# Twelve chained transformer stages on one core: experts summed as they finish, the turns of self-attention in four banks, paired norms by algebra, linear attention in halves, the last cross stage entered in rounds

### What does this kernel compute?

```python
x = x + L0_xattn(ln(x), ctx); x = x + L0_attn(ln(x)); x = x + L0_ffn(ln(x))
x = x + L1_xattn(ln(x), ctx); x = x + L1_attn(ln(x)); x = x + L1_ffn(ln(x))
x = x + L2_xattn(ln(x), ctx); x = x + L2_attn(ln(x)); x = x + L2_ffn(ln(x))
x = x + L3_xattn(ln(x), ctx); x = x + L3_attn(ln(x)); x = x + L3_ffn(ln(x))

# L0_ffn, L2_attn, L2_ffn hold a self-attention of 16 heads over the 128 rows
# experts (E = 8), L0_ffn; L2_ffn and L3_ffn have 512 hidden units each instead of 256
h1 = gelu(einsum('bsd,edf->ebsf', mla_out, w1) + b1)
h2 = einsum('ebsf,efd->ebsd', h1, w2) + b2
return hs + 0.3 * einsum('bse,ebsd->bsd', combine, h2)
# L1_ffn begins: a second norm on the normed x
xn = (x - mean(x)) / sqrt(std(x, ddof=1) + 1e-5)
# L2_ffn begins: layernorm(x, scale, bias) on the normed x
# L3_attn, linear attention with decay, then a squared-relu layer
state = state * dt + gt * (kt[:, None] * vt[None, :]); yt = qt @ state
y = y @ Wproj.T; yn = y * rsqrt(mean(y * y) + eps)
return y + square(max(yn @ Wfc.T, 0)) @ Wcp.T
# L3_ffn: experts silu(x @ gate) * (x @ up) @ down, top 2 of 8
```

### Which lines change?

- Self-attention (three stages): the four groups of turned probabilities go to banks 4, 5, 0 and 1 instead of 4 and 5 by turns; the weighted sums are made in two halves in banks 6 and 7, one read out by ACT, one by DVE; the sums that are divided by are folded first.
- Mixtures of experts: each expert's output is added when its own matmuls are done, not after the last expert; the last experts have banks of their own. l0f takes its output biases by one matmul with the routing weights and loads them as 8x128 instead of spread over 128 partitions; l2f places experts 0 to 3 ahead of the last group's second matmuls.
- l1f and l2f start with two norms in a row; the factors of both are now worked out from one mean and variance.
- l1x begins with 16 instead of 64 matmuls of `keep`.
- l3x starts its scores after the projection of the first pair of heads; the rest of the projections follow inside the first rounds.
- l3a does its projections, products, scan and read-out in two halves of 512 columns; the norm before the squared-relu layer is applied behind it as a factor 1/(mean square + eps), and the turned projection comes from a matmul of its own.

The diff, cut to its core; longer runs of removed and unchanged lines, which stand in the functions above, are left out:

```diff
+TURNED = (4, 5, 0, 1)
...
-            load("l0f_b2", b2rows, dram["l0f_b2"].partition_broadcast(P))
+            load("l0f_b2", b2rows[0:E, 0:P], dram["l0f_b2"].rearrange("(e d) -> e d", d=P))
...
             keep(26, 7)
             for g in range(4):
                 pe.wait_ge(A.sem, A.at((tag, "exp", g)))
-                if g >= 2:
-                    taken(pe, tag, g - 2)
                 for j in range(4):
-                    m = tr(ps[:, 4 + g % 2, j * P:(j + 1) * P], probs[:, 1, (4 * g + j) * P:(4 * g + j + 1) * P])
+                    m = tr(ps[:, TURNED[g], j * P:(j + 1) * P], probs[:, 1, (4 * g + j) * P:(4 * g + j + 1) * P])
                 m.then_inc(T.sem, T.now((tag, "t", g)))
                 if g < 3:
-                    keep((6, 8, 4)[g], 7)
+                    keep((6, 6, 10)[g], 7)
             pe.wait_ge(V.sem, V.at(tag + ".v"))
...
+            for half in range(2):
+                for i, g in enumerate((half, 2 + half)):
+                    taken(pe, tag, g)
+                    for j in range(4):
+                        v = 9 * (4 * g + j)
+                        m = mm(ps[32 * j:32 * j + 32, 6 + half, i * P:(i + 1) * P], vaug[:, v:v + 32],
+                               probsT[:, g, j * P:(j + 1) * P])
+                m.then_inc(T.sem, T.now((tag, "U", half)))
+            for bank, const, name in ((5, "places", ".sums"), (4, "place", ".fold")):
+                for half in range(2):
+                    steps = V if half else A
+                    if bank == 5:
+                        pe.wait_ge(steps.sem, steps.at((tag, "gathered", half)))
+                    for i, g in enumerate((half, 2 + half)):
+                        o = (2 * half + i) * P
+                        m = mm(ps[:, bank, 0:P], at[const][:, 96 - 32 * g:224 - 32 * g], probs[:, 1, o:o + P],
+                               half == i == 0, half == i == 1)
+                m.then_inc(T.sem, T.now(tag + name))
+            keep(10, 2)
...
-            for g in (0, 2):
+            for g in (0, 2, 3):
                 dve.wait_ge(T.sem, T.at((tag, "t", g)))
...
+                nc.vector.tensor_copy(probsT[:, g, :], ps[:, TURNED[g], :]).then_inc(V.sem, V.now((tag, "e", g)))
+            dve.wait_ge(T.sem, T.at((tag, "U", 1)))
+            nc.vector.tensor_copy(probs[:, 1, 2 * P:4 * P], ps[:, 7, 0:2 * P]).then_inc(V.sem, V.now((tag, "gathered", 1)))
+            dve.wait_ge(T.sem, T.at(tag + ".sums"))
+            vl(dve, nc.vector.reciprocal(tA[:, :], ps[:, 5, 0:P]))
             dve.wait_ge(T.sem, T.at(tag + ".fold"))
-            vl(dve, nc.vector.reciprocal(tA[:, :], ps[:, 5, 0:P]))
             nc.vector.tensor_tensor(tB[:, :], ps[:, 4, 0:P], tA[:, :], ALU.mult).then_inc(V.sem, V.now(tag + ".o"))
...
+            act.wait_ge(T.sem, T.at((tag, "t", 1)))
+            nc.scalar.copy(probsT[:, 1, :], ps[:, TURNED[1], :]).then_inc(A.sem, A.now((tag, "e", 1)))
+            act.wait_ge(T.sem, T.at((tag, "U", 0)))
+            nc.scalar.copy(probs[:, 1, 0:2 * P], ps[:, 6, 0:2 * P]).then_inc(A.sem, A.now((tag, "gathered", 0)))
...
+        out_bank = {"l0f": (4, 4, 4, 4, 5, 5, 3, 3), "l2f": (4, 4, 4, 4, 5, 5, 2, 3), "l3f": (4, 4, 4, 4, 5, 5, 6, 7)}
...
+        def moe_tensor(pe, tag, w_in, w_gate, w_out, xT, per, between):
             ng = tag_groups[tag]
-            def made(g):
+            def made(g, j):
                 if w_gate is None:
-                    pe.wait_ge(A.sem, A.at((tag, "a", g)))
-                else:
+                    pe.wait_ge(A.sem, A.at((tag, "a", g, j)))
+                elif j in (0, 3):
                     pe.wait_ge(V.sem, V.at((tag, "g", g)))
...
                     if g >= 2:
-                        made(g - 2)
+                        made(g - 2, 3)
                     for j in range(4):
...
                     m.then_inc(T.sem, T.now((tag, "h", g)))
-                if g == 4 and midway is not None:
-                    midway(pe)
+                if g in between:
+                    between[g](pe)
                 if g:
-                    made(g - 1)
                     for j in range(4):
+                        made(g - 1, j)
                         c = 4 * (g - 1) + j
                         e = c // per
-                        m = mm(ps[:, 4 + e // 4, (e % 4) * P:(e % 4 + 1) * P],
+                        m = mm(expert(tag, e),
...
+                def turn_weights(pe):
+                    pe.wait_ge(V.sem, V.at("l0f.comb"))
+                    tr(ps[0:E, 6, 0:P], s[:, 48:56]).then_inc(T.sem, T.now("l0f.combT"))
+                def weigh_biases(pe):
+                    pe.wait_ge(V.sem, V.at("l0f.combT"))
+                    loaded(pe, "l0f_b2")
+                    mm(ps[:, 7, 0:P], tG[0:E, :], b2rows[0:E, 0:P]).then_inc(T.sem, T.now("l0f.b2"))
+                moe_tensor(pe, tag, at["w_l0f.w1"], None, at["w_l0f.w2"], tD[:, :], 2, {3: turn_weights, 4: weigh_biases})
...
-                mix_vector(dve, tag, s[:, 48:56], xb[:, :])
+                dve.wait_ge(V.sem, V.at("l0f.comb"))
+                dve.wait_ge(T.sem, T.at("l0f.combT"))
+                nc.vector.tensor_copy(tG[0:E, :], ps[0:E, 6, 0:P]).then_inc(V.sem, V.now("l0f.combT"))
+                def group(e):
+                    return 1 if e < 4 else e // 2
+                m = mix_vector(dve, tag, s[:, 48:56], range(5), xb[:, :], group)
+                dve.wait_ge(T.sem, T.at("l0f.b2"))
+                vl(dve, nc.vector.tensor_tensor(xb[:, :], m, ps[:, 7, 0:P], ALU.add))
+                mix_vector(dve, tag, s[:, 48:56], range(5, E), xb[:, :], group)
...
+        def mix_vector(dve, tag, comb, experts, src, group):
+            for e in experts:
+                dve.wait_ge(T.sem, T.at((tag, "o", group(e))))
                 last = e == E - 1
                 dst = xs[:, 1 - x_at[tag], :] if last else (tE, tF)[e % 2][:, :]
-                o = probs[:, 0, e * P:(e + 1) * P] if biases else ps[:, 4 + e // 4, (e % 4) * P:(e % 4 + 1) * P]
-                m = nc.vector.scalar_tensor_tensor(dst, o, comb[:, e:e + 1], src, ALU.mult, ALU.add)
+                m = nc.vector.scalar_tensor_tensor(dst, expert(tag, e), comb[:, e:e + 1], src, ALU.mult, ALU.add)
                 if last:
...
                 src = dst
+            return src
...
-                    keep(64, 0)
+                    keep(16, 0)
...
+                x = xs[:, x_at[tag], :]
+                vl(dve, nc.vector.bn_stats(st[:, :], x))
                 vl(dve, nc.vector.bn_aggr(mv[:, 0:2], st[:, :]))
...
+                nc.vector.tensor_scalar(mv[:, 3:4], mv[:, 1:2], P / (P - 1.0), None, ALU.mult)
+                nc.vector.tensor_scalar(mv[:, 2:3], mv[:, 1:2], EPS, None, ALU.add).then_inc(V.sem, V.now("l1f.var"))
+                dve.wait_ge(G.sem, G.at("l1f.rstd"))
+                nc.vector.tensor_scalar(roots[:, 2:3], roots[:, 1:2], roots[:, 0:1], 1e-5, ALU.mult,
+                                        ALU.add).then_inc(V.sem, V.now("l1f.xx"))
+                vl(dve, nc.vector.tensor_scalar(xn[:, :], x, mv[:, 0:1], roots[:, 0:1], ALU.subtract, ALU.mult))
                 dve.wait_ge(G.sem, G.at("l1f.xx"))
-                nc.vector.tensor_scalar(tA[:, :], xn[:, :], mv[:, 0:1], mv[:, 3:4], ALU.subtract,
-                                        ALU.mult).then_inc(V.sem, V.now("l1f.xh"))
+                nc.vector.tensor_scalar(tA[:, :], xn[:, :], roots[:, 3:4], None, ALU.mult).then_inc(V.sem, V.now("l1f.xh"))
...
+                def place(e):
                     pe.wait_ge(V.sem, V.at(("l2f.perm", e)))
-                    m = mm(ps[:, 6, 0:P], perm[:, e * P:(e + 1) * P], probs[:, 0, e * P:(e + 1) * P], e == 0, e == E - 1)
+                    pe.wait_ge(V.sem, V.at(("l2f.eo", e)))
+                    return mm(ps[:, 6, 0:P], perm[:, e * P:(e + 1) * P], probs[:, 0, e * P:(e + 1) * P], e == 0, e == E - 1)
+                def place_first(pe):
+                    for e in range(4):
+                        place(e)
+                moe_tensor(pe, tag, at["w_l2f.w1"], None, at["w_l2f.w2"], xnT[:, :], 4, {4: rank, 8: place_first})
+                for e in range(4, E):
+                    m = place(e)
...
+                x = xs[:, x_at[tag], :]
+                vl(dve, nc.vector.bn_stats(st[:, :], x))
+                vl(dve, nc.vector.bn_aggr(mv[:, 0:2], st[:, :]))
+                nc.vector.tensor_scalar(mv[:, 2:3], mv[:, 1:2], EPS, None, ALU.add)
+                nc.vector.tensor_scalar(mv[:, 3:4], mv[:, 1:2], 1.0 + EPS, EPS * EPS, ALU.mult,
+                                        ALU.add).then_inc(V.sem, V.now("l2f.var"))
+                dve.wait_ge(G.sem, G.at("l2f.rstd"))
+                vl(dve, nc.vector.tensor_scalar(xn[:, :], x, mv[:, 0:1], roots[:, 1:2], ALU.subtract, ALU.mult))
+                vl(dve, nc.vector.tensor_tensor(tA[:, :], xn[:, :], at["ln1_s"], ALU.mult))
+                nc.vector.tensor_tensor(tA[:, :], tA[:, :], at["ln1_b"], ALU.add).then_inc(V.sem, V.now("l2f1.h"))
```

(133 more changed lines are left out.)

283 lines of the change are left out of this document (99 added, 184 removed).

### What did one profiled run look like?

How to read it: one execution, slowest core, us unless ns; L and a number is a source line. 1 busy time by engine, 2 the same in 40 slices (tenths; PEclk the granted TensorE clock), 3 DMA queues, 4 the chain that set the end, 5 groups by cost and what they waited for, 6 DMA issues and landing times.

```text
span 553.7 us, 10384 instructions
## 1 busy us (share of the span) xinstructions
PE 481.9 (87%) x4252; PEld 387.3 (70%) x4252; DVE 339.2 (61%) x807; ACT 233.4 (42%) x464; POOL 66.1 (12%) x129
## 2 busy tenths in 40 slices
PE   8988998999763958899988789779999999999695
PEld 6856885554553857555456679659999999889595
DVE  5565379872358746988225555466777778645433
ACT  7115426778101423166713336165556565501031
POOL 1310123000015021100022005300000000010000
PEclk9989999999995889999999999989999999999999
DMA  7809002900367436500030000000000000055000
GB/s 275 375 21 201 14 2 47 202 1 2 107 256 280 192 106 240 192 1 2 1 115 1 1 2 2 1 0 1 1 1 1 2 0 1 1 226 231 2 1 5
DMA packets 8018, 43.10 MB, mean 78 GB/s; under 512 B 1114, under 2 KB 3738, under 8 KB 5146
## 3 DMA queue, kind: packets, MB, share of 16 engines
q1 hardware_dynamic: 6388, 33.77, 18.5%
q0 software_dynamic: 1584, 8.68, 4.3%
HBM read 35.76 MB, written 0.08 MB: 65 GB/s over the span
## 4 chain that ended last, share of the span: by engine, by line
PE 63%; DVE 18%; DMA 6%; ACT 5%; issue 4%; POOL 3%; SPq 1%; POOLq 0%; DVEq 0%; ACTq 0%
PE banks L269 57%; PE banks L272 6%; DMA p_const<-in_const 3%; DVE peaks L1472 3%; DMA region<-in_tree_f,leaf_no 1%; ACT probs L1541 1%; DMA region<-in_tree_q,leaf_no 1%; POOL mv L364 1%; ACT probs L720 1%; DVE probs L609 1%; DVE xnT L377 1%; DVE xn L358 1%; DVE nmax L608 1%; DVE nmax L605 1%; SPq L295 1%
## 5 line engine op out<-in xcount | busy, mean ns | idle before, releaser
L269 PE MATMUL banks<-identb 128*128 128x128 bf16 x1106 | 78.6, 226 | 18.5 <-DMA region<-in_tree_q,leaf_no 10.1
L269 PEld LDWEIGHTS banks<-identb 128*128 128x128 bf16 x1106 | 70.9, 102 | 24.7 <-DMA region<-in_tree_q,leaf_no 10.5
L1472 DVE TENSOR_REDUCE peaks<-banks 128x1 f32<-128x1024 f32 x64 | 75.4, 1218 | 8.6 <-PE banks L269 7.6
L2385 DVE TENSOR_REDUCE small<-banks 128x1 f32<-128x1024 f32 x32 | 39.1, 1221 | 23.3 <-PE banks L269 23.1
L272 PE MATMUL banks<-p_first,probs 128*128 128x128 f32 x320 | 44.8, 276 | 7.5 <-DVE weights_lo L2395 2.1
L2473 ACT CAST weights_hi<-banks 128x512 fp32r<-128x512 f32 x64 | 35.5, 587 | 31.4 <-PE banks L272 26.9
L2395 DVE TENSOR_TENSOR weights_lo<-banks,weights_hi 128x512 fp32r<-128x512 f32 x64 | 41.6, 683 | 10.6 <-ACT weights_hi L2473 10.6
L272 PEld LDWEIGHTS banks<-p_first,probs 128*128 128x128 f32 x320 | 36.4, 141 | 16.2 <-issue 6.0
L1541 ACT ACTIVATE probs<-banks 128x512 f32<-128x512 f32 x64 | 33.4, 602 | 27.1 <-PE banks L269 26.8
L1541 ACT ACTIVATE probs<-banks,seen 128x512 f32<-128x512 f32 x64 | 38.8, 687 | 12.6 <-PE banks L269 12.6
L2464 ACT ACTIVATE probs<-banks,nmax 128x1024 f32<-128x1024 f32 x32 | 35.6, 1115 | 18.7 <-DVE nmax L2389 18.6
(11 more groups left out here) (461 smaller groups left out, 881.4 us busy)
## 6 DMA issues: line engine op xcount, KB each, us to landing
region<-in_w_l2f SPq DMA_DIRECT2D x1, 4096.0 KB, 13.3
region<-in_w_l3f SPq DMA_DIRECT2D x1, 4096.0 KB, 13.3
region<-in_w_b SPq DMA_DIRECT2D x1, 3076.0 KB, 13.4
values<-in_ctx SPq DMA_DIRECT2D x2, 1024.0 KB, 7.8
region<-in_w_l0f SPq DMA_DIRECT2D x1, 2048.0 KB, 21.6
keys_l1x<-shared SPq DMA_DIRECT2D x8, 256.0 KB, 4.2
keys_l2x<-probsT SPq DMA_DIRECT2D x8, 256.0 KB, 5.1
region<-in_w_l3d SPq DMA_DIRECT2D x1, 2048.0 KB, 17.0
```

The lines of the kernel that those rows point to most:

```text
L269: return nc.tensor.matmul(o, lhsT, rhs, start=start, stop=stop)
L1472: nc.vector.tensor_reduce(peaks[:, h // 4 % 2, i:i + 1], ps[:, 2 * a:2 * a + 2, :], AX.XY, ALU.max, negate=True).then_inc(VM.sem, VM.now(( ...
L2385: return nc.vector.tensor_reduce(small[:, half:half + 1], ps[:, 2 * half:2 * half + 2, :], AX.XY, ALU.max)
```

### What were the times without the change?

| | before |
|---|---|
| time, median of 3 | 555.61 us |
| the profiled execution, its own time | 555.55 us |
| its span in the profile | 553.7 us |
| PE, DVE, ACT, POOL busy | 87%, 61%, 42%, 12% |
| PE's share of the chain that ended last | 63% (DVE 18%, DMA 6%, ACT 5%) |
| mean granted clock of TensorE | 0.97 of full |
| DMA | 43.10 MB, mean 78 GB/s |

### What happened to the run time?

The kernel now needs 4.5% less time.

| | before | after |
|---|---|---|
| time, median of 3 | 555.61 us (554.93 to 557.3) | 531.43 us (530.8 to 532.17) |
| profiled execution: its time, its span | 555.55, 553.7 us | 532.17, 530.4 us |
| ratio after to before | | 0.9553, 95% interval 0.9528 to 0.9578 |
| PE, DVE, ACT busy | 481.9, 339.2, 233.4 us | 471.4, 335.1, 235.0 us |

The page of the changed kernel: its span, the busy time by engine, the granted clock in 40 slices, and the shares of the chain that ended last.

A forecast was written before the change was run, and what follows sets the result against it. The prediction took the kernel as one chain of small dependent steps, so time saved in a stage is saved at the end. Savings of 26.2 us gave 529.4 us; about 1 us for seams made 530.5 us, between 525.5 and 538.5.

The forecast's parts named there:

- Self-attention: In three self-attention stages, four banks, two smaller read-outs and sums folded first were to save 2.2 us each, 6.6 us together.
- Experts: In l0f, l2f and l3f, adding outputs before the last matmuls end was to save 3.2, 1.4 and 2.7 us.
- the term for l2f: In l2f's experts, 1.4 us saved, since early placements ahead of the last matmuls in PE's queue give back part.
- Paired norms: One pass over the data and one trip to GpSimd fewer: 2.0 us saved in l2f, 1.5 us in l1f.
- Entry of the last cross stage: The entry of l3x was to gain 0.8 us, its moved matmuls returning within the rounds.
- Linear attention: In l3a, halves and the norm as a late factor were to save 8.0 us together.
- The halves: In l3a, working in halves was to let DVE work under PE and save 4.2 us.
- The norm as a late factor: In l3a, applying the norm as a late factor was to take another 3.8 us off.
- seams: Where queues run into each other, about 1 us was added to the forecast time.
- The way to the other side: Fewer fillers might drop TensorE's clock to half in l1x, ending at about 594 us; slower overall had chance 0.02.

### Why was the prediction right, and where its steps were off?

**The main cause.** The kernel is a serial chain of small steps, and the change took waits out of it; that the engines had less to do isn't the cause of what was tested. The stages are named by layer and kind: l0f, l2f and l3f hold the experts, l1f is the tree, l3x the last cross-attention, l3a linear attention. With all instructions kept and only the sums made to wait for the last expert, the time went from 531.4 to 537.9 us, and the three expert stages grew by 5.40 us. In the same trace l1x took 1.09 us more by a lower granted clock, l3x 1.59 us more and l1f 2.25 us less. With linear attention alone put back the time was 538.2 us, with 6.55 us more in that stage and at most 0.07 us in any ahead of it. With the turned probabilities in two banks again the three self-attentions grew by 1.59 us. Together these runs give back 13.5 of the 23.4 us between the two profiled executions; for the rest the stage lengths say where it arose, and no run parts the causes.

**Self-attention: 2.2 us in each of three stages were forecast, 2.02, 2.02 and 2.03 us measured.** The mechanism was right. Turning in two banks again cost 0.53 us a stage, so the four banks are a quarter of it; the rest goes with halved read-outs and with folding the sums first, which lets the 0.96 us reciprocal run beside the second fold; those two were not measured apart.

**Experts: 3.2, 1.4 and 2.7 us were forecast for l0f, l2f and l3f, and 3.64, 2.81 and 2.58 measured.** The mechanism was right, and the term for l2f was sized at half. In l0f x came 0.95 instead of 4.16 us behind the last matmuls, 3.21 us as forecast; the other 0.43 us arose ahead of that. For l2f the forecast said that the early placements, which stand ahead of the last matmuls in TensorE's queue, give part back. They gave back little: groups of four matmuls that stand one behind the other follow every 0.89 us, so the last group started only 0.44 us behind the last activation, and from the last activation group's start to x it took 3.61 instead of 5.82 us. The forecast also counted nothing for the loop ahead of it: from the first residual to that last activation group it took 16.8 instead of 17.4 us. The second matmuls now start after each activation of 0.29 us and no longer after all four (1.15 us), which fits, but no run alters that alone. Making the sums and placements wait for the last expert gave back 2.09 us in l0f, 0.66 us in l2f and 2.65 us in l3f, so most of l2f's gain isn't the early sum itself.

**Paired norms: 2.0 us in l2f and 1.5 us in l1f were forecast.** For l1f the way from its first statistics to the turn fell from 4.33 to 2.90 us, 1.43 us, as forecast. The stage as a whole gained 0.74 us in this pair of traces; l1f took from 54.41 to 56.66 us with the same code. For l2f the stage's head gained 0.90 us. This step missed, in the sentence that one pass and one trip to GpSimd fewer gives 2.0 us. VectorE had the norm ready 2.90 instead of 4.77 us after x, 1.87 us sooner, but two other things stood right behind it. The turn of the norm now waits in TensorE's queue behind 16 matmuls of the folded weights, 16 fillers (matmuls whose result nobody reads) and three matmuls of the mask, and the projections wait for ScalarE to read out folded weights (two copies, 1.93 us). With the fillers removed the turn came 0.89 us sooner, and only 0.25 us reached the projections.

**Entry of the last cross stage: 0.8 us were forecast, none came.** This step missed as well. The forecast said that the moved matmuls return within the rounds and yet counted the gain. The scores do start 0.9 us sooner. But in the third round four of the moved matmuls take about 1.1 us of TensorE, and it then stands idle for 1.26 us behind a remainder of queries that VectorE makes late; after that the lead, 2.97 us about 20 us earlier, is 0.16 us. With the old entry alone the stage took 144.58 us, against 144.46 us, and that with a lower granted clock in the old entry's trace (0.60 in one stretch of 4 us), which cost it 1.53 us. At a like clock the new entry is the longer one: 145.66 to 146.05 against 144.31 to 144.58 us where the clock dipped.

**Linear attention: 8.0 us were forecast, 6.57 measured.** The mechanism was right and two terms were too large. The halves, which let VectorE work under TensorE, were to give 4.2 us: from the read-out of the turned input to the gathered output it took 13.3 instead of 16.8 us, so 3.5 us. In the trace VectorE stands idle for 1.76 us before the first half's second product, since the decay comes from a VectorE reciprocal of 0.94 us, four matmuls and then a ScalarE pass of 0.69 us that the product waits for. The norm as a late factor was to give 3.8 us, and the rest of the stage behind the gathered output gained 3.1 us.
That product and the ScalarE pass read the same PSUM bank. The Trainium skill, page "PSUM — Partial Sum Buffer", section "PSUM bank collisions raise a hardware error", says that two engines may not read one bank in the same partitions at once; in this kernel a semaphore holds the product back, and it starts at 489.94 us, 0.13 us after the pass ends. No run here let them overlap, so none shows what an overlap would do.

**The whole.** The terms that were too large (linear attention 1.4 us, l2f's norm 1.1, the entry 0.95, l1f 0.8 in this pair of traces, self-attention 0.5, l3f's experts 0.1) outweighed those too small (the experts of l0f and l2f 1.9, and 0.2 in stages forecast as unchanged) by 2.8 us. 1 us had been allowed for seams, so the forecast of 530.5 us met 531.43. That it came so close is partly luck, the cancelling of errors.

**The way to the other side** was TensorE's clock falling in l1x when fillers are removed, to about 594 us with the whole stage at half clock. In the changed kernel's trace the clock stays full through l1x. (The 63.48 us of TensorE work that the forecast took stand in a stretch that ends 7 us ahead of the stage; over the whole stage it is 69.02 us in the changed kernel.) The risk is real where the gap opens, but small: when the sums were made late again, with the same 16 fillers, TensorE was idle for 2.58 us at l1x's start, the granted clock in the two stretches of 4 us there was 0.79 and 0.78, and the stage took 1.09 us longer. With 64 fillers and early sums, on the other hand, the stage took 1.82 us longer, because they were still running when the norm was ready.
The Trainium skill, page "TensorE: Matmul & The Clock Gate", section "What's actually happening", says that a clock gate passes more pulses when the array has been active; the drop behind the idle 2.58 us agrees.

### What carries over to other kernels?

In a chain of small dependent stages, cost a change by what stands on the chain at that place, and ask at once what waits right behind it: a shortened norm brought 0.90 us of 2.0, since a read-out by another engine ended almost as late. A shorter way in is worth nothing if the work moved out of it comes back in a later round with a wait of its own: the last cross stage was 2.97 us ahead at its first matmul with the weights and 0.16 us ahead about 20 us later. Starting a consumer after each producer instead of after each group of four may pay at the head of a loop as well as at its tail (0.6 and 2.2 us in l2f, together with the other edits there).

Fillers that keep a clock up are tied to the gap that they fill. When the work before them gets shorter, their number has to shrink with it (64 cost 1.82 us), and when it gets longer, a number that was enough no longer is (16 cost 1.09 us by a lower clock).

### What did the runs show of the hardware?

The same code ran at two lengths in the last cross stage. TensorE pauses there at the entry and for about 1.6 us in the first round. In three traces the clock stayed full (144.5 us); in three others a stretch behind one of these pauses had only 0.63 to 0.94 of it (145.7 to 146.1 us). So a gap that harms nothing in one execution costs 1.2 to 1.6 us in the next. The same matmuls behind the pause of the first round, up to the first one with the weights, took 4.64 us at full clock (354.99 to 359.63 us in the changed kernel) and 6.17 us in two executions where the clock fell there (354.47 to 360.64 us with the turned probabilities in two banks). With the old entry of this stage both traces show the dip.

The tree stage l1f, whose code did not differ between the changed kernel and its variants, took from 54.41 to 56.66 us, a spread of 2.25 us, more than most parts of this change are worth. Its granted clock is half while it waits for gathered rows, and the executions differ in how long it stays so afterwards. Stretches of 4 us follow, with the busy time of PE, PEld, DVE, ACT and POOL, and then the granted clock, DMA's share and its GB/s. First the changed kernel, then the one with the turned probabilities in two banks, where the stage took 54.58 us:

```profile
168.00:172.00 4.00, 2.68 (x22) 2.41 (x20) 3.90 (x27) 1.48 (x5) 3.09 (x4) 0.50 0.93 335
172.00:176.00 4.00, 4.00 (x21) 4.00 (x20) 3.90 (x35) 0.97 (x4) 0.62 (x1) 0.51 0.99 404
```

```profile
168.00:172.00 4.00, 2.68 (x25) 2.42 (x23) 3.90 (x28) 1.03 (x4) 3.09 (x4) 0.67 0.99 355
172.00:176.00 4.00, 3.78 (x34) 3.59 (x33) 3.93 (x35) 1.60 (x6) 1.08 (x1) 1.00 0.98 393
```

A reciprocal of VectorE over 16 partitions and 128 elements took 0.94 us, and one over 128 partitions and 128 elements 0.96 us, where a copy of 128 partitions and 128 elements takes 0.29 us.
